# Decayed attention: the weights follow the scores at nine units for ten, and the maxima's rows are turned in one run with the second diagonal step

### What is the reference?

```
B, T, D = 2, 1024, 128;  H = 16 heads of 8 channels
q, k, v = x @ Wq.T + bq, x @ Wk.T + bk, x @ Wv.T + bv      # each (B, T, H, 8)
scores  = einsum('bqhd,bkhd->bhqk', q, k) * 8 ** -0.5
lag     = abs(idx[:, None] - idx[None, :])
scores  = scores * exp(-alpha * lag)                       # decayed, then softmax
attn    = softmax(scores, axis=-1)
out     = einsum('bhqk,bkhd->bqhd', attn, v) @ Wo.T + bo
...     # gated attention with expert projections, a mixture, a selective scan, a second mixture
```

### What was edited?

Four things change in the attention. The distance from scores to weights (`LAG`) becomes 9 units for 10. TensorE turns the rows of the maxima at the start of step 1, for between the scores and the values of step 0, and then all eight transposes of step 1 in one run, for four ahead of the scores and four behind. GpSimd makes the rows of the maxima in four instructions over both pairs of heads, for nine; the negation goes away, since the extra rows of the keys hold minus one for one. The copy of the rows to the queries' second side (`spread`) is issued after the unit 2 steps into the weights of the chunk, for 3.

```diff
-TWO_ONES = float(np.array([0x3F803F80], np.uint32).view(np.float32)[0])
+TWO_MINUS_ONES = float(np.array([0xBF80BF80], np.uint32).view(np.float32)[0])
...
-    LAG, AHEAD, BEHIND = 10, 2, 2
+    LAG, AHEAD, BEHIND = 9, 2, 2
...
-                step(nc.gpsimd.tensor_scalar(t.negmax, t.rowmax[:, at:at + CHUNK], -1.0, None, ALU.mult))
-                maxima = t.negmax.rearrange("p (i e q) -> p e q i", i=2, e=2)
-                rest = t.rest8.rearrange("p (e q i) -> p e q i", e=2, q=2)
-                part = lambda e, a: t.lines[:, c % 2, :, :, KT * e + a]
-                for e in range(2):
-                    ins = nc.gpsimd.tensor_copy(part(e, 0), maxima[:, e])
-                step(ins)
-                for e in range(2):
-                    ins = nc.gpsimd.tensor_tensor(rest[:, e], maxima[:, e], part(e, 0), ALU.subtract)
-                step(ins)
-                for e in range(2):
-                    ins = nc.gpsimd.tensor_copy(part(e, 1), rest[:, e])
-                step(ins)
-                for e in range(2):
-                    ins = nc.gpsimd.tensor_tensor(part(e, 2), rest[:, e], part(e, 1), ALU.subtract)
-                ins.then_inc(z.lines_ready, 1)
+                maxima = t.rowmax[:, at:at + CHUNK].rearrange("p (i e q) -> p q i e", i=2, e=2)
+                rest = t.rest8.rearrange("p (q i e) -> p q i e", q=2, i=2)
+                part = lambda a: t.lines[:, c % 2, :, :, a::KT]
+                step(nc.gpsimd.tensor_copy(part(0), maxima))
+                step(nc.gpsimd.tensor_tensor(rest, maxima, part(0), ALU.subtract))
+                step(nc.gpsimd.tensor_copy(part(1), rest))
+                nc.gpsimd.tensor_tensor(part(2), rest, part(1), ALU.subtract).then_inc(z.lines_ready, 1)
...
-                if k - LAG >= 0 and (k - LAG) % QB == 3:
+                if k - LAG >= 0 and (k - LAG) % QB == 2:
                     spread((k - LAG) // QB, k)
...
                 elif s == 1:
+                    turn_lines(c)
                     turn(b, 1, c, 0)
+                    turn(b, 1, c, 1)
                 else:
                     across(b, s, c)
-
-            def rest_of_weights(b):
-                c, s = divmod(b, QB)
-                if s == 0:
-                    turn_lines(c)
-                elif s == 1:
-                    turn(b, 1, c, 1)
...
-                if 0 <= k - LAG < UNITS:
-                    rest_of_weights(k - LAG)
                 if 0 <= k - LAG - BEHIND:
                     values(k - LAG - BEHIND)
```

More of the change, by code:

```diff
@@ L571, in attention_tiles @@
     t.rowmax = take(32)
-    t.negmax, t.rest8 = take(8), take(8)
+    t.rest8 = take(8)
     t.bias = take(2)
@@ L689, in _ @@
         def _(pool):
-            nc.gpsimd.memset(t.kf0_pairs, TWO_ONES)
+            nc.gpsimd.memset(t.kf0_pairs, TWO_MINUS_ONES)
             nc.gpsimd.memset(t.vstat[0][:, :, :, :], 0.0)
@@ L1002, in _ @@
                     pool.wait_ge(m.before_stored, 2 * BEFORE_STORED)
-                    nc.gpsimd.memset(t.kf1_pairs, TWO_ONES)
+                    nc.gpsimd.memset(t.kf1_pairs, TWO_MINUS_ONES)
                     nc.gpsimd.memset(t.vstat[1][:, :, :, :], 0.0).then_inc(z.v_ready, 1)
```

### What does the profiler show before the change?

One profiled execution on the slowest core, in us unless ns is written; L12 is line 12 of the kernel. 1 busy time (PEld: TensorE's weight loads), 2 busy tenths in 40 slices (PEclk: granted clock), 3 DMA queues, 4 the chain that ended last, 5 costly groups with the idle time before them and its releaser, 6 DMA issues. The chain is left out here.

```text
span 565.7 us, 10243 instructions; the slowest of 8 cores (559.2 to 565.7 us)
## 1 busy us (share of the span) xinstructions
PE 483.8 (86%) x3476; PEld 305.5 (54%) x3476; DVE 421.5 (75%) x910; ACT 373.4 (66%) x681; POOL 252.9 (45%) x444
## 2 busy tenths in 40 slices
PE   2816999999999999868899899899789777678997
PEld 2611443434434443347678684677656565567786
DVE  3589988998999897177688647767689799983432
ACT  3571687888888888855542365686368599974532
POOL 4257888688678768180000000004103698843200
PEclk9965899999999999988999999999988866757888
DMA  5046734864330000000000000000360000000000
GB/s 145 12 107 203 239 106 122 263 179 130 106 81 2 2 2 2 2 1 1 1 1 0 1 1 2 0 1 1 113 230 1 0 1 0 2 1 1 0 1 9
DMA packets 9588, 29.29 MB, mean 52 GB/s; under 512 B 2496, under 2 KB 3520, under 8 KB 9280
## 3 DMA queue, kind: packets, MB, share of 16 engines
q1 hardware_dynamic: 7804, 26.20, 15.5%
q10 hardware_dynamic: 1348, 1.90, 1.3%
q0 software_dynamic: 384, 0.53, 0.4%
HBM read 23.38 MB, written 5.24 MB: 51 GB/s over the span
## 5 line engine op out<-in xcount | busy, mean ns | idle before, releaser
L1198 ACT ACTIVATE attention_arena<-bank 128x512 f32<-128x512 f32 x256 | 140.6, 596 | 37.8 <-PE bank L1050 29.9
L1179 DVE CUSTOM_DVE_ANT_0 attention_arena<-bank,attention_arena 128x1024 f32<-128x1024 f32 x128 | 149.6, 1221 | 5.6 <-PE bank L1037 5.1
L962 POOL TENSOR_TENSOR attention_arena<-attention_arena 128x256 f32<-128x256 f32 x128 | 76.7, 613 | 24.4 <-DVE attention_arena L1179 23.1
L1116 PE MATMUL bank<-attention_arena 128*32 128x256 f32 x1024 | 81.6, 391 | 0.4 <-ACT attention_arena L1198 0.2
L2009 POOL TENSOR_TENSOR scaled_low<-ffn_tile,scaled_high 128x512 fp32r<-128x512 f32 x8 | 10.3, 1294 | 135.8 <-ACT scaled_high L2073 135.8
L1037 PE MATMUL bank<-attention_arena 64*128 64x512 bf16 x256 | 51.5, 401 | 19.0 <-DMA attention_arena<-k_parts 13.3
L2526 POOL TENSOR_TENSOR mixer_arena<-mixer_arena 128x1536 f32<-128x1536 f32 x15 | 51.6, 3443 | 5.0 <-ACT mixer_arena L2454 5.0
L115 PE MATMUL bank<-ident 128*128 128x128 f32 x340 | 48.0, 298 | 0.0
L115 PEld LDWEIGHTS bank<-ident 128*128 128x128 f32 x340 | 46.0, 213 | 3.0 <-issue 2.5
L1086 PE MATMUL bank<-attention_arena 51*128 51x256 bf16 x384 | 37.6, 274 | 2.8 <-ACT attention_arena L1198 1.3
L1116 PEld LDWEIGHTS bank<-attention_arena 128*32 128x32 f32 x1024 | 20.2, 108 | 34.6 <-ACT attention_arena L1198 23.4
(11 more groups left out here) (405 smaller groups left out, 1031.8 us busy)
## 6 DMA issues: line engine op xcount, KB each, us to landing
late<-exp_w SPq DMA_DIRECT2D x1, 4694.5 KB, 16.9
attention_arena<-q_parts SPq DMA_DIRECT2D x32, 96.0 KB
ffn_tile<-ffn_w SPq DMA_DIRECT2D x1, 3072.0 KB, 14.8
attention_arena<-before_folded SPq DMA_DIRECT2D x8, 144.0 KB
attention_arena<-k_parts SPq DMA_DIRECT2D x24, 48.0 KB
attention_arena<-q_parts SPq DMA_DIRECT2D x16, 64.0 KB
attention_arena<-q_folded SPq DMA_DIRECT2D x7, 144.0 KB
attention_arena<-after_folded SPq DMA_DIRECT2D x7, 144.0 KB
```

The source lines that it names most:

```text
L962: nc.gpsimd.tensor_tensor(own(k), own(k), t.rowmax[:, k % 32:k % 32 + 1].broadcast_to([P, 2 * P]), ALU.subtract).then_inc(z.lowered, 1)
L1116: mm = nc.tensor.matmul(pv[32 * h:32 * (h + 1), :], t.vstat[g % 2][:, j, h, :], t.probsT[:, b % PROBS, h // 2, h % 2, :], start=(s == 0), ...
L1179: nc.vector.tensor_tensor_reduce(weighted(k), score[k % 2][:, :], t.decay[:, start:start + T], 1.0, NEG, ALU.mult, ALU.max, t.rowmax[:, k ...
L1198: nc.scalar.activation(t.probsT[:, b % PROBS, e].rearrange("p q t -> p (q t)"), tiles[tile_of(b, e) % 3], ACT.Exp).then_inc(z.emptied, 1)
```

### What were the times without the change?

| what | number |
| --- | --- |
| median of 2 runs | 562.49 us |
| the profiled execution | 567.55 us |
| its span on the slowest core (core 2) | 565.7 us |
| spans of the 8 cores | 559.2 to 565.7 us |
| TensorE clock granted, mean over the span, by core | 0.902 to 0.954 |
| clock granted from 70 to 250 us, the attention | 1.00 |
| 190 to 220 us: busy PE, DVE, ACT, POOL | 29.68, 26.66, 25.69, 22.70 us |

### Did it help?

The edit cost 1.0% of the run time.

The change made the kernel slower. It took 571.17 us (median of 11 runs, 566.49 to 573.87) against 564.46 us (median of 10); the ratio is 1.0105, with a 95% interval of 1.0067 to 1.0143, or 5.9 us on 564.46. The profiled execution alone doesn't show it: its slowest core has a span of 565.5 us, where the one of before has 565.7. That core of before, core 2, ran its execution at a mean granted clock of 0.902, low behind the attention, where cores 4 to 7 read 0.938 to 0.948 and took 559.2 to 561.3 us. What tells is the attention stage, core against core.

A forecast was written before the change was run, and what follows sets the result against it. ScalarE's exponentials set the pace in steps 2 to 7, TensorE in steps 0 and 1 and their run-up. Gains 2.4 + 1.2 + 2.0 = 5.6 us; 562.5 - 5.6 = 556.9 us, between 553.5 and 561.5.

The forecast's parts named there:

- The step that failed: GpSimd's copy of the maxima's rows to the second side: a unit more of slack before its reading step, 2.0 us regained.
- The term of +2.0 us: Waits for that copy: ScalarE's 3.5 us for products, TensorE's weight loads' 3.8 us; 2.0 us counted as regained, part overlapping.
- The step that GpSimd has slack: Attention loop: GpSimd and VectorE have slack in both groups of steps, so GpSimd's five fewer instructions shorten nothing by themselves.
- The run of eight transposes: TensorE, step 1: one run of eight (1.03 us) for two fours (1.18) saves 0.15 us a chunk, 2.4 over 16.
- Nine units for ten: Pipeline fill: LAG 9 starts the first weights one unit earlier, one VectorE instruction of 1.22 us; 1.2 us gained.
- The risk that was named: VectorE's copy of the maxima's rows waits 0.5 us longer a chunk; 8 us lost against 5.6, 565 us; no separate chance.

### Why was the prediction wrong?

**The main cause.** GpSimd makes constant rows for a later layer after unit 3 of each chunk of 8 units. Once a chunk VectorE pauses, since it waits for TensorE to turn the rows of the maxima, and GpSimd, which works on VectorE's units, pauses with it. With a distance of nine units that pause moved ahead of the constant rows, which had filled it, and GpSimd's copy of the maxima's rows to the queries' second side, which two chunks in four need, came right behind them. In every fourth chunk TensorE then waited 1.82 us for the copy, where it had waited 0.33, and in 28 of the 32 such chunks of the 8 cores its granted clock fell to a half behind the wait. The chunk took 14.25 us for 11.50. With the constant rows made one unit earlier, and nothing else altered, the chunk took 11.01 us and the kernel 559.0 us, 0.73% under the kernel before (by the ratio) instead of 1.05% over it. With nine units for ten as the only change to the kernel before, the kernel took 571.2 us, 1.64% over.

**The step that failed.** The forecast was 5.6 us less time, and it came out 5.9 us more. It said that the copy "now has a unit more of slack before the step that reads it", and counted 2.0 us as regained from it. That was read from loop indices: issued two units earlier, read one earlier. GpSimd took its work in the order of its program (the copy began at 123.82 us, behind constant rows that ended at 123.76), so what counts is what stands ahead of the copy there, and when GpSimd can begin it. Two things were left out: the 1.8 us of constant rows at exactly the unit to which the copy moved, and VectorE's pause, tied to the distance as the copy is, while the constant rows are tied to the unit. Both stood in the trace of before: in the same chunk there, GpSimd made the rows from 117.38 to 119.34 us, while VectorE waited for the turned maxima and copied them (116.75 to 118.29). The term of +2.0 us came out as about -8.7: three such chunks, each 2.9 us longer than it would have been (14.25 - 11.50, and 0.14 that the other chunks gained and these didn't).

**Why three and not four.** There are four such chunks. The first lies ahead of unit 32, whose scores wait for the keys of the next four heads. Before, all 8 cores waited there for the keys' DMA, 1.0 to 4.0 us; after, one core waited, for 1.0 us. The first loss was largely hidden in that wait: from VectorE's first unit to the fifth chunk's first transposes it was 58.6 to 63.1 us on the cores of before, and 57.7 to 59.3 after. From there to the first transposes of the sixteenth chunk it was 123.5 us before on core 2 (104.70 to 228.17) and 130.5 after on core 3 (105.88 to 236.35): 7.0 us longer. (All 8 cores of before had 123.5 there; six of after had 130.4 to 130.6, and two, where the clock stayed once, 129.1.) Less the unit of distance, 1.2 us gained ahead of that stretch, it makes 5.8, against 5.9 measured. This is an account of one execution of each kernel, and no kernel tested the hiding by itself, so the close agreement is in part luck.

**The step that GpSimd has slack.** The forecast took GpSimd as idle enough that nothing on it matters. Its busy share (45%) said so, but already before the change it was the last to release TensorE in every fourth chunk, by 0.33 us. Its slack is an average over the chunk; behind a pause it had none.

**The run of eight transposes** was forecast to save 0.15 us a chunk, and in the trace it did: 10.97 against 11.13 us in two kernels that differ in TensorE's order alone, which is that run and the place of the maxima's rows together. Over 16 chunks that is about the forecast's 2.4 us, in the stage; between the times of those two kernels it was 0.2%, about 1 us, and not clear of the noise. No kernel isolated GpSimd's shorter steps (four instructions for nine): with TensorE's old order the ordinary chunk took 11.13 us with four and 11.12 with nine.

**Nine units for ten** was forecast at 1.2 us. In the traces it is there: from VectorE's first unit to the first transposes it was 12.52 us on six cores of the kernel before, and 11.37 to 11.38 on all eight of the changed one. In the time of the kernel it isn't seen. With the constant rows made one unit earlier, nine units took 559.0 us; with ten units and the rest of the change kept it was 558.3. Their ratios to the kernel before, 0.9927 and 0.9942, have intervals that overlap, so a gain of that size is neither shown nor excluded there.

**The risk that was named** was VectorE: its longer pause would carry into the loop and cost 8 us. The pause did grow, by less than the 0.5 us a chunk that was feared: VectorE's 16 copies of the maxima's rows waited 21.9 us in all for 17.6, and 1.01 us for 0.85 in a chunk with the early copy. But with the same pause of 1.01 us and the constant rows made one unit earlier that chunk took 11.01 us, less than the 11.50 of before, so the longer pause wasn't the loss. This rival had the sign right, 565 us or 2.4 over the 562.5 it started from, and neither the size (5.9) nor the mechanism.

**The clock.** The forecast had no term for it. Chunks with the wait and a full clock took 12.81 us, with a fall 14.19 to 14.28, for 11.50 before, so about half of the loss in such a chunk is the half clock. The clock isn't at 1.00 through the whole attention of the kernel before either, as its core 2 alone would suggest: on five of its cores it fell once, behind waits of 2.10 to 4.00 us for the keys of unit 32. The Trainium skill says on the page "TensorE: Matmul & The Clock Gate", in "Part 1: The HAM clock gate", that TensorE's clock is gated by how busy the engine has lately been, between two rates, and that the watch runs freely, not in step with the kernel. The traces agree with the two rates: the granted clock read 0.50 and 1.00. They fit a watch that isn't in step with the kernel, without showing it: the same wait of 1.81 us brought the fall in one chunk of core 0 and not in another.

### What carries over to other kernels?

When a software pipeline's distance changes, everything placed by the loop's own index stays where it is, and everything placed relative to the distance moves; list, engine by engine, what now stands side by side in its program, and where its pause falls. Work that nothing waits for belongs at the index where its engine pauses anyway: here making the constant rows one unit earlier took the changed kernel from a ratio of 1.0105 to the kernel before to one of 0.9927. On TensorE, a wait that grew by 1.5 us cost up to 2.9, since the granted clock could fall behind it, so the price of a wait there includes what the matmuls after it will take.

### What did the runs show of the hardware?

- TensorE's granted clock fell to half behind waits of 1.8 us in 28 of 32 cases after the change, and in 22 of 32 with nine units alone. Behind waits of 0.33 us in the kernel before it didn't. With nine units alone five cores also waited 0.99 to 1.01 us once and kept the clock, in chunks of 12.16 us; core 0 waited 1.02 and then 0.56 us, and fell. The length of the wait alone didn't decide it: with ten units and the rest of the change kept, the clock fell on core 4 at a wait of 1.64 us for the keys and stayed on core 5 at one of 2.15. Chunks with a fall were 1.38 to 1.48 us longer than those with the same wait and none.
- GpSimd's copy of 3 partitions by 512 elements took 0.60 us (bf16), as long as its subtraction over 128 partitions by 256 (0.61 us, fp32). Two such copies, 1.27 us, are what the products waited for; the constant rows ahead of them took 1.8 us (0.31 and 1.50).
- The keys for unit 32 came late on all 8 cores of the kernel before (1.02 to 4.00 us), and again on all 8 when the constant rows were made earlier (0.96 to 3.97 us). A gain that lets TensorE reach that point earlier would be given back there; no kernel isolated this.
